# Product-key selection half a block earlier, input products early in the block, recurrent steps 13 behind

## The chip, the cores and the metric

One core of a Trainium2 chip runs the whole program. The metric is device microseconds of one execution; a time is the median of three runs. The engines, each with its own queue worked off in order, are TensorE (PE in the rows; PEld its weight loads), VectorE (DVE), ScalarE (ACT), GpSimd (POOL) and SyncE (SP), which issues the DMAs here.

## What is computed

Two layers on x (16 x 256 tokens, 256 wide). Layer 0: a mixture of experts conditioned on a second input, then a product-key memory. Layer 1: a recurrent cell along the 256 time steps, then attention and a second mixture. The change concerns the middle:

```python
q = xn @ w_q.T                      # two halves, 8 heads
s, i = top_k(q . keys, 8)           # per half and head, of 64 keys
scores, pk = top_k(sx + sy, 8)      # of the 64 pairs
o = gelu(x . key_in[idx]) * softmax(scores)
x1 = x + sum(o * key_out[idx])
xW = x1 @ Wx + b
step: a = xW[t] + h @ Wh            # four gates of 256
      c = sig(f) * c + sig(i) * tanh(g);  h = sig(o) * tanh(c)
```

## The kernel before

The product-key stage and the recurrence run in one loop (`peer_tensor`, `peer_scalar`, `peer_vector`, `peer_sync`), written out by hand: each engine's program is a list of calls, and semaphores hold one engine for another. The 4096 tokens are 32 blocks of 128 (8 time steps x 16 rows). A turn i of the loop works on several blocks at once, in 16 half-slots `jp` of TensorE, which are 8 slots k of the others. A turn is called by the block whose output it makes: "block i" is turn i.

- `gdense_tensor` (line 815): the dense products of block i+2 with all key_in rows; ScalarE puts gelu into G (823).
- The selection of block i+2. `sim_tensor` (845, 846) makes two products into PSUM banks 0 and 1; VectorE takes the 8 best and their places (`best_vector` 852, `place_vector` 859), their pairs (866, 867), the 8 best pairs (873, 881), splits the indices (888 to 891), matches (898) and gathers them into rows Z (`rows_vector`, 905 to 923); ScalarE takes Exp (928). TensorE transposes Z into bank 1 (`ztrans_tensor` 935), ScalarE copies it to R16 (943, 944), VectorE forms the low part of the weights (`ztrans_vector` 949, 950) and from R16 four groups of onehots per block (`onehot_vector` 958 to 964).
- For block i+1, `wgroup_tensor` (976) multiplies the onehots into weights per key, and `wgroup_vector` (985) puts them on G ("reweighting").
- For block i, `outmm_tensor` (995) multiplies G with key_out; `x1_vector` (1005) adds x.
- For block i-1, x1 is transposed (`x1_tensor` 1018, 1019), `xw_tensor` (1029) makes the input products xW in banks 0 and 1, `xw_vector` (1037) takes them out, and `xw_sync` writes them to DRAM (1041) and reads them back turned (1046) into `xWl`, eight steps deep.
- One recurrent step per slot: `seed_scalar` (1064) puts xW of the next step into PSUM, `step_tensor` (1056) adds h @ Wh, ScalarE and VectorE do the cell (1068 to 1086). In turn i, slot k, step t = 8i - 16 + k.

Banks 0 and 1 are shared: the second selection product waits until `ztrans_vector` has read bank 1, the transposes and the first product until `xw_vector` has read the input products. `xWl` is one buffer, so the reads of a block wait until the last block's seeds are used.

After the loop 16 steps are left (the "tail"). Behind each stands one transposition for the layer norm of the attention (`norm1_tensor`, 1290) and two products into an unused bank (1135).

Of the kernel before, what the change touches and what calls it, by code (L numbers as in the profile page):

```python
# [43 lines left out]
def build(nc, I, out):  # L44
# [4 lines left out]
    with ctx:  # L49
# [693 lines left out]
        def prep_vector(e):  # L743
# [28 lines left out]
            e.memset(xWl, 0.0)  # L772
# [21 lines left out]
        R16 = take(4, 64, dt=f16)  # L794
        xr = take(2, 256)
        x1 = take(2, 256)
        xWn, xWl = take(1024), take(8, 256)
# [140 lines left out]
        def ztrans_scalar(e, blk):  # L938
            tp = bank(1)[:, 0:384].rearrange("p (a b) -> p a b", a=3)
            e.wait_ge(s["z_tr"], blk + 1)  # L940
            if blk:
                e.wait_ge(s["xy"], 12 * blk)
            e.activation(R16[0:64, 0:3], tp[0:64, :, 0:64], ACT.Copy)
            e.activation(R16[64:128, 0:3], tp[64:128, :, 64:128], ACT.Copy).then_inc(s["zr"], 1)

        def ztrans_vector(e, blk):
            tp = bank(1)[:, 0:384].rearrange("p (a b) -> p a b", a=3)
            e.wait_ge(s["zr"], blk + 1)
            e.tensor_tensor(R16[0:64, 3], tp[0:64, 2, 0:64], R16[0:64, 2], ALU.subtract)
            e.tensor_tensor(R16[64:128, 3], tp[64:128, 2, 64:128], R16[64:128, 2], ALU.subtract).then_inc(s["zv"], 1)  # L950

        def onehot_vector(e, blk, r):
            b, n, t0 = r % 2, 4 * blk + r, 16 * r
# [4 lines left out]
            e.tensor_tensor(Y12[b][:, 1], iota_pairs(32), pairs(R16[:, 1, t0:t0 + 16], 32), ALU.is_equal).then_inc(s["xy"], 1)  # L958
            e.tensor_tensor(X[b], iota_pairs(128), pairs(R16[:, 0, t0:t0 + 16], 128), ALU.is_equal)  # L959
            e.wait_ge(s["xy"], 3 * n + 1)  # L960
            e.tensor_tensor(Y12[b][:, 0], Y12[b][:, 1], pairs(R16[:, 2, t0:t0 + 16], 32),
                            ALU.mult).then_inc(s["xy"], 1)
            e.wait_ge(s["xy"], 3 * n + 2)
            e.tensor_tensor(Y12[b][:, 1], Y12[b][:, 1], pairs(R16[:, 3, t0:t0 + 16], 32),
# [74 lines left out]
        def xw_sync(e, blk):  # L1039
# [3 lines left out]
            if blk:  # L1043
# [16 lines left out]
        def seed_scalar(e, t):  # L1060
            if t % 8 == 0:
                e.wait_ge(s["xwl"], 64 * (t // 8) + 64)
            e.wait_ge(s["gt"], t)
            e.activation(gate_ps, xWl[:, t % 8], ACT.Copy).then_inc(s["seed"], 1)  # L1064
# [22 lines left out]

        def step_of(i, k):
            t = 8 * i - 16 + k
            return range(t, t + 1) if t >= 0 else ()  # L1090

        def seed_of(i, k):
            t = 8 * i - 15 + k
            return range(t, t + 1) if 0 <= t < 8 * NBLK else ()

        def peer_tensor(e):
# [3 lines left out]
            for i in range(-3, NBLK):  # L1100
                past, mid, more = i >= 1, 0 <= i + 1 < NBLK, 0 <= i + 2 < NBLK
                for jp in range(16):
# [7 lines left out]
                    if more and jp == (6 if i == -2 else 0):  # L1110
                        if i == -2:
                            sim_tensor(e, 0, 0)
                        sim_tensor(e, i + 2, 1)
# [12 lines left out]
            x1_tensor(e, NBLK - 1)  # L1126
            xw_tensor(e, NBLK - 1, 0)
            xw_tensor(e, NBLK - 1, 1)
            for k in range(16):
                for t in step_of(NBLK, k):  # L1130
                    step_tensor(e, t)
                norm1_tensor(e, 2 * k, 2 + k % 4)
                if k < 15:
# [3 lines left out]
        def peer_scalar(e):  # L1137
            e.wait_ge(s["g_on"], 1)
            for i in range(-3, NBLK):
                past, mid, more = i >= 1, 0 <= i + 1 < NBLK, 0 <= i + 2 < NBLK  # L1140
                for k in range(8):
# [8 lines left out]
                    if past and k == 3:  # L1150
                        x1_scalar(e, i - 1)
                    if more and k == 7:
# [3 lines left out]
                    if more and k == 5:  # L1156
                        topk_scalar(e, i + 2)
                    if i == -2 and k == 2:
                        sim_norm_scalar(e, 0)
                    if k == 6 and 0 < i + 3 < NBLK:  # L1160
                        sim_norm_scalar(e, i + 3)
            x1_scalar(e, NBLK - 1)
            for k in range(16):
# [6 lines left out]
                norm1_scalar(e, 2 * k, 2 + k % 4)  # L1170

        def peer_vector(e):
            for i in range(-3, NBLK):
                past, mid, more, b = i >= 1, 0 <= i + 1 < NBLK, 0 <= i + 2 < NBLK, i + 2
                for k in range(8):
                    for t in step_of(i, k):
                        cell_vector(e, t)
                    if more:
                        if k in (1, 2):
                            place_vector(e, b, 4 * k - 4, 4 * k - 2)  # L1180
                        elif k == 3:
                            pairs_vector(e, b)
                        elif k == 4:
                            best2_vector(e, b, 0, 4)
                        elif k == 5:
                            split_vector(e, b)
                        elif k == 6:
                            match_vector(e, b)
# [8 lines left out]
                    if past and k == 5:  # L1197
                        xw_vector(e, i - 1)
                    if more:
                        if k == 0:  # L1200
                            best_vector(e, b, 0, 8)
# [1092 lines left out]
```

## Time and profile before

| what | value |
|---|---|
| median of 3 runs | 3052.31 us (3050.68 to 3053.47) |
| the profiled execution | 3050.78 us, span 3049.0 us |
| PE busy | 2860.4 us, 94% |
| DVE, ACT, POOL busy | 1922.5, 1192.5, 482.0 us |
| granted TensorE clock, mean | 0.977 |

The page divides the span into 40 slices. The loop fills the slices from about 0.38 to 2.02 ms. PE's busy time there is nearly the span, but this says little by itself: where the engine waits a moment in each step, as in the tail, the slices are still at 7 or 8 tenths. So the stages are read one by one, by windows and by the order in time of each engine's instructions.

### The profile page before, as it was taken

The page shows a single profiled execution, that of the slowest core. Times are in us where ns is not written, and L with a number is a line of the kernel's source. Part 1 is how long each engine was busy: PE and PEld are TensorE (multiplying, and loading weights), DVE is VectorE, ACT ScalarE, POOL GpSimd, SP SyncE. Part 2 cuts the span into 40 slices and gives each one's busy share as a digit, 9 for nine tenths or more (in the row PEclk, how much of TensorE's full clock was granted, in tenths as well). Part 3 has the DMA queues.
Part 4 walks back from the last instruction along what each step waited for, and adds up shares of the span by engine and source line. Part 5 has one row for each costly group of instructions (what it writes and reads, how often), then busy time and mean ns, then how long its engine had stood idle before and what let it go on. Part 6 is the DMA issues. An engine that isn't in the chain of part 4 may idle for free.

```text
span 3049.0 us, 72342 instructions
## 1 busy us (share of the span) xinstructions
PE 2860.4 (94%) x28562; PEld 2196.5 (72%) x28562; DVE 1922.5 (63%) x6594; ACT 1192.5 (39%) x2713; POOL 482.0 (16%) x615
## 2 busy tenths in 40 slices
PE   8889989999999999999999999768999849999998
PEld 4766478777777777777777776445666638999998
DVE  4543487777777777777777777355677654444443
ACT  1332233333333333333333333234555514555554
POOL 0773000000000000000000000022333303333333
PEclk9999989999999999999999999889999969999999
DMA  3336200111010111101010110111222132222222
GB/s 138 127 102 212 83 21 22 28 28 33 22 36 19 36 26 29 33 23 36 19 36 25 30 33 22 39 29 40 68 75 61 48 107 46 39 36 39 37 38 32
DMA packets 89825, 148.87 MB, mean 49 GB/s; under 512 B 17121, under 2 KB 72417, under 8 KB 86273
## 3 DMA queue, kind: packets, MB, share of 16 engines
q1 hardware_dynamic: 68896, 106.90, 12.5%
q0 software_dynamic: 20448, 37.32, 5.8%
q8 instruction: 228, 3.74, 0.5%
q14 instruction: 109, 0.89, 0.1%
q10 hardware_dynamic: 144, 0.03, 0.0%
HBM read 95.93 MB, written 48.27 MB: 47 GB/s over the span
## 4 chain that ended last, share of the span: by engine, by line
PE 81%; DVE 7%; issue 3%; POOL 3%; DMA 3%; ACT 2%; SPq 1%; POOLq 0%; DVEq 0%; ACTq 0%
PE ps L995 15%; PE ps L815 14%; PE ps L2005 8%; PE ps L2020 8%; PE ps L1056 8%; PE ps L976 4%; PE ps L1029 3%; PE ps L263 2%; PE ps L264 2%; PE ps L845 2%; PE ps L846 2%; PE ps L275 2%; POOL ys_scratch L474 2%; PE ps L1393 1%; PE ps L1497 1%
## 5 line engine op out<-in xcount | busy, mean ns | idle before, releaser
L815 PEld LDWEIGHTS ps<-arena 128*128 128x128 f32 x4096 | 538.0, 193 | 32.6 <-ACT arena L823 5.8
L995 PE MATMUL ps<-arena 128*128 128x256 f32 x2048 | 551.5, 393 | 1.0 <-DVE arena L1005 0.9
L815 PE MATMUL ps<-arena 128*128 128x128 f32 x4096 | 541.3, 276 | 5.3 <-ACT arena L823 5.2
L995 PEld LDWEIGHTS ps<-arena 128*128 128x128 f32 x2048 | 355.3, 190 | 161.8 <-issue 129.1
L823 ACT ACTIVATE arena<-ps 128x256 f32<-128x256 f32 x512 | 192.3, 382 | 466.0 <-PE ps L815 465.0
L1056 PE MATMUL ps<-arena 128*16 128x256 f32 x4096 | 272.2, 383 | 23.6 <-DVE arena L1086 23.1
L1738 POOL MEMSET arena<- 128x3072 f32 x1 | 2.7, 2658 | 1685.4 <-PE ps L995 1685.4
L2005 PE MATMUL ps<-arena 128*128 128x128 f32 x2272 | 267.3, 276 | 0.7 <-DVE arena L2077 0.7
L2005 PEld LDWEIGHTS ps<-arena 128*128 128x128 f32 x2272 | 261.3, 193 | 1.2 <-DVE arena L2077 1.1
L2020 PE MATMUL ps<-arena 128*128 128x256 f32 x1136 | 256.8, 379 | 0.0
L1077 DVE SCALAR_TENSOR_TENSOR arena<-arena 128x128 f32<-128x128 f32 x256 | 73.7, 288 | 275.8 <-ACT arena L1068 275.6
L1068 ACT ACTIVATE arena<-ps 128x256 f32<-128x256 f32 x256 | 97.9, 382 | 337.7 <-PE ps L1056 337.7
L2020 PEld LDWEIGHTS ps<-arena 128*128 128x128 f32 x1136 | 210.5, 190 | 25.7
L1464 DVE TENSOR_REDUCE arena<-ps 128x2 f32<-128x512 f32 (+1 forms) x192 | 156.0, 863 | 72.2 <-PE ps L1453 72.2
L1056 PEld LDWEIGHTS ps<-arena 128*16 128x16 f32 x4096 | 94.9, 96 | 139.4 <-issue 65.1
L2104 DVE TENSOR_TENSOR arena<-ps,arena 128x256 f32<-128x256 f32 x71 | 30.1, 425 | 224.9 <-PE ps L2020 224.9
L2137 POOL DMA_INDIRECT out<-arena x71 | 114.6, 1615 | 320.7 <-DVE arena L2110 317.7
L985 DVE TENSOR_TENSOR arena<-arena,ps 128x1024 f32<-128x1024 f32 x128 | 151.8, 1186 | 8.7 <-PE ps L976 8.5
L959 DVE TENSOR_TENSOR arena<-arena 128x2048 f16<-128x2048 f16 x128 | 155.5, 1215 | 0.0
L1064 ACT ACTIVATE ps<-arena 128x256 f32<-128x256 f32 x256 | 99.2, 388 | 119.4 <-DMA arena<-xw_scratch 112.3
L2039 ACT ACTIVATE arena<-ps,arena 128x128 f32<-128x128 f32 x142 | 57.2, 454 | 210.7 <-PE ps L1994 210.7
L2047 ACT ACTIVATE arena<-arena 128x2048 f32 x71 | 135.5, 1908 | 3.2 <-PE ps L2020 2.9
(286 smaller groups left out, 4712.3 us busy)
## 6 DMA issues: line engine op xcount, KB each, us to landing
xw_scratch<-arena SPq DMA_DIRECT2D x32, 512.0 KB, 2.6
arena<-xw_scratch SPq DMA_DIRECT2D x128, 128.0 KB, 4.2
arena<-in_W SPq DMA_DIRECT2D x16, 1024.0 KB, 5.2
arena<-ys_scratch SPq DMA_DIRECT2D x16, 512.0 KB, 5.1
xn_scratch<-arena SPq DMA_DIRECT2D x32, 129.0 KB, 2.6
arena<-in_xT SPq DMA_DIRECT2D x8, 512.0 KB, 8.5
arena<-in_kinT SPq DMA_DIRECT2D x1, 4096.0 KB, 17.0
arena<-in_xtb SPq DMA_DIRECT2D x32, 128.0 KB, 2.3
```

Source lines behind the costliest of these rows:

```text
L815: m = e.matmul(bank(b)[:, 128 * i:128 * i + 128], kin[:, k, 2 * jp + i, :], xcT[:, k, 128 * blk:128 * blk + 128], start=(k == 0), stop=(k ...
L823: e.activation(G[blk % 2][:, 2 * jp:2 * jp + 2, :], bank(2 + jp % 2)[:, 0:256].rearrange("p (a b) -> p a b", a=2), ACT.Gelu).then_inc(s["G ...
L959: e.tensor_tensor(X[b], iota_pairs(128), pairs(R16[:, 0, t0:t0 + 16], 128), ALU.is_equal)
L976: m = e.matmul(bank(4 + half)[:, 32 * q:32 * q + 32], X[b][p0:p0 + 64, q // 2, :, q % 2], Y12[b][p0:p0 + 64, i, q // 2, :, q % 2], start=( ...
L985: e.tensor_tensor(gv, gv, bank(4, 2).rearrange("p (g t j) -> p g j t", g=2, j=32), ALU.mult).then_inc(s["A"], 1)
L995: m = e.matmul(bank(7)[:, 0:256], G[blk % 2][:, j, :], kout[:, j, :], start=(j == 0), stop=(j == 31))
L1056: m = e.matmul(gate_ps[32 * g:32 * g + 16], hT_, Wh[:, k, 256 * g:256 * g + 256], start=False, stop=(k == 1), skip_group_check=True)
L1464: e.tensor_reduce(mx[q % 2][:, :, c, 4 * v + j:4 * v + j + n].rearrange("p b j -> p j b"), bank(j, n).rearrange("p (j b k) -> p j b k", b= ...
L2005: m = e.matmul(bank(b)[:, 128 * (f % 4):128 * (f % 4) + 128], Wb1[i][:, k, 128 * f:128 * f + 128], hb[i][:, k], start=(k == 0), stop=(k == 1))
L2020: m = e.matmul(bank(6 + i)[:, 0:256], hid[i][:, f], Wb2[i][:, f], start=(f == 0), stop=(f == 7))
L2047: e.activation(Wb2[n % 2].rearrange("p a b -> p (a b)").unsqueeze(1), Wr2[:, bass.ds(r, 1)], ACT.Copy).then_inc(s["a_w2"], 1)
L2137: e.indirect_dma_start(x2d, bass.IndirectOffsetOnAxis(ap=tok[:, n:n + 1], axis=0), yb[n % NX], None, compute_op=ALU.add).then_inc(s["acc"] ...
```

## The change

1. The loop starts at turn -2 and not at -3 (turn -3 had no work). The first half of the selection of block i+3 (products, best, place, pairs) now stands in the second half of turn i, the second half (best pairs to `ztrans_vector`) in slots 0 to 3 of the next turn. In turns from 1 on, TensorE's transposes and the first selection product stand in jp 6, the second product in jp 7. For block 0 the first half stands ahead of VectorE's loop.
2. The transposes of x1 and the two input products move from jp 6, 7 and 10 to jp 1, 3 and 4; `xw_vector` from slot 5 to slot 2.
3. Steps run 13 behind and not 16 (`LAG`): the tail has 13 steps. The input products of block 31 stand between its first steps; its 16 layer-norm transpositions start at slot 2, two per slot at first, and ten pairs of unused products stay.
4. `xWl` becomes three buffers of four steps, each filled by four DMAs of half the size, with semaphores per half; R16 becomes two.

```diff
-            e.memset(xWl, 0.0)
+            for h in range(3):
+                e.memset(xWl[h], 0.0)
...
-            if blk:
-                e.wait_ge(s["seed"], 8 * blk)
-            for g in range(4):
-                e.dma_start(xWl[32 * g:32 * g + 16], xwd[blk % 2, :, 256 * g:256 * g + 256].rearrange("(t b) n -> b t n", b=16)
-                            ).then_inc(s["xwl"], 16)
+            for h in range(2):
+                if blk >= 2:
+                    e.wait_ge(s["seed"], 8 * blk - 8 + 4 * h)
+                if blk:
+                    e.wait_ge(s[f"xwl{h}"], 64 * blk)
+                for g in range(4):
+                    e.dma_start(xWl[(2 * blk + h) % 3][32 * g:32 * g + 16],
+                                xwd[blk % 2, 64 * h:64 * h + 64, 256 * g:256 * g + 256].rearrange("(t b) n -> b t n", b=16)
+                                ).then_inc(s[f"xwl{h}"], 16)
...
+        LAG = 13
+        def turn_of(i):
+            return {-2: 14, -1: 10, 0: 8}.get(i, 6)
+        def norms_of(k):
+            return range(max(0, 2 * k - 4), max(0, 2 * k - 2)) if k < 7 else range(k + 3, k + 4)
...
-                    if past and jp == 6:
+                    if past and jp == 1:
                         x1_tensor(e, i - 1)
-                    if past and jp == 7:
+                    if past and jp == 3:
                         xw_tensor(e, i - 1, 0)
-                    if past and jp == 10:
+                    if past and jp == 4:
                         xw_tensor(e, i - 1, 1)
-                    if more and jp == 14:
+                    if more and jp == turn_of(i):
                         ztrans_tensor(e, i + 2)
-                    if jp == 15 and 0 < i + 3 < NBLK:
+                    if next_ and jp == turn_of(i):
                         sim_tensor(e, i + 3, 0)
+                    if next_ and jp == turn_of(i) + 1:
+                        sim_tensor(e, i + 3, 1)
...
+                        if k == 0:
+                            best2_vector(e, i + 2, 4, 8)
+                            place2_vector(e, i + 2)
                         elif k == 2:
+                            rows_vector(e, i + 2)
+                        elif k == 3:
+                            ztrans_vector(e, i + 2)
```

How the queues change is read from three places. Line numbers after the change are 1 to 6 higher in these functions.

TensorE, before: the end of a turn and the start of the next, from the transposes (935) to the second selection product (the second 845, 846); 1056 is a step.

```order
L935 MATMUL ps<-arena 128x128 x3
L995 MATMUL ps<-arena 128x256 x2
L815 MATMUL ps<-arena 128x128 x4
L845 MATMUL ps<-arena 128x512
L846 MATMUL ps<-arena 128x512
L1056 MATMUL ps<-arena 16x256 x8
L995 MATMUL ps<-arena 128x256 x2
L815 MATMUL ps<-arena 128x128 x4
L845 MATMUL ps<-arena 128x512
L846 MATMUL ps<-arena 128x512
```

TensorE, after: slot 3 of a full turn, from the group product of slot 2 (978) over the step of slot 3 (1062) to the second selection product.

```order
L978 MATMUL ps<-arena 128x32 x64
L1062 MATMUL ps<-arena 16x256 x8
L997 MATMUL ps<-arena 128x256 x2
L816 MATMUL ps<-arena 128x128 x4
L936 MATMUL ps<-arena 128x128 x3
L846 MATMUL ps<-arena 128x512
L847 MATMUL ps<-arena 128x512
L997 MATMUL ps<-arena 128x256 x2
L816 MATMUL ps<-arena 128x128 x4
L846 MATMUL ps<-arena 128x512
L847 MATMUL ps<-arena 128x512
```

A step no longer stands between the two selection products, and the first follows the transposes directly.

VectorE, before: from the last instruction of `rows_vector` (923) over cell and hidden (1077 to 1086), reweighting (985) and x1 (1005) to `ztrans_vector`.

```order
L923 COPY arena<-arena 128x128
L1077 SCALAR_TENSOR_TENSOR arena<-arena 128x128
L1079 SCALAR_TENSOR_TENSOR arena<-arena 128x64
L1084 SCALAR_TENSOR_TENSOR arena<-arena 128x64
L1086 STREAM_TRANSPOSE arena<-arena 128x2x32
L985 TENSOR_TENSOR arena<-arena,ps 128x2x32x16
L1005 TENSOR_TENSOR arena<-ps,arena 128x256
L949 TENSOR_TENSOR arena<-ps,arena 64x64
L950 TENSOR_TENSOR arena<-ps,arena 64x64
```

VectorE, after: the same piece, in slots 2 and 3.

```order
L924 COPY arena<-arena 128x128
L1083 SCALAR_TENSOR_TENSOR arena<-arena 128x128
L1085 SCALAR_TENSOR_TENSOR arena<-arena 128x64
L1090 SCALAR_TENSOR_TENSOR arena<-arena 128x64
L1092 STREAM_TRANSPOSE arena<-arena 128x2x32
L987 TENSOR_TENSOR arena<-arena,ps 128x2x32x16
L960 TENSOR_TENSOR arena<-arena 128x512
L961 TENSOR_TENSOR arena<-arena 128x2048
L963 TENSOR_TENSOR arena<-arena 128x512
L966 TENSOR_TENSOR arena<-arena 128x512
L951 TENSOR_TENSOR arena<-ps,arena 64x64
L952 TENSOR_TENSOR arena<-ps,arena 64x64
```

A group of onehots (960 to 966) now stands where x1 stood, ahead of `ztrans_vector`.

VectorE, after: turn -1, from the best of block 2 (853) to the last reweighting of block 0 (the second 987).

```order
L853 MAX arena<-ps 128x8 x16
L860 MAX_INDEX arena<-arena,ps 128x8 x2
L987 TENSOR_TENSOR arena<-arena,ps 128x2x32x16
L960 TENSOR_TENSOR arena<-arena 128x512
L961 TENSOR_TENSOR arena<-arena 128x2048
L963 TENSOR_TENSOR arena<-arena 128x512
L966 TENSOR_TENSOR arena<-arena 128x512
L860 MAX_INDEX arena<-arena,ps 128x8 x14
L867 CAST arena<-arena 128x2x8x8
L868 TENSOR_TENSOR arena<-arena 128x512
L987 TENSOR_TENSOR arena<-arena,ps 128x2x32x16
```

Before, the best, places and pairs of block 2 stood behind the last reweighting of block 0, in turn 0.

## Rows read from the trace of the kernel before

**Rows 1.** Windows: us; busy (count) PE, PEld, DVE, ACT, POOL; clock; DMA; GB/s.

```profile
520.00:1878.00 1358.00, 1357.35 (x16702) 1026.26 (x16695) 1011.20 (x4026) 508.67 (x1336) 0.00 (x0) 1.00 0.13 29
...
1921.00:1925.00 4.00, 3.80 (x21) 2.16 (x22) 2.48 (x7) 1.03 (x3) 0.00 (x0) 0.50 0.10 33
...
1966.00:1986.00 20.00, 15.27 (x150) 8.56 (x151) 9.64 (x40) 7.96 (x26) 0.00 (x0) 1.00 0.10 30
```

**Rows 2.** Timeline, PE, steady blocks: start, us, engine, line, operation, out<-in, count.

```profile
1002.18 0.49 PE L935 MATMUL ps<-arena 128*128 128x128 f32 x3
1002.51 1.03 PE L995 MATMUL ps<-arena 128*128 128x256 f32 x4
...
1008.03 1.05 PE L815 MATMUL ps<-arena 128*128 128x128 f32 x8
...
1011.51 1.05 PE L815 MATMUL ps<-arena 128*128 128x128 f32 x8
...
1860.91 0.97 PE L976 MATMUL ps<-arena 64*128 64x32 f16 x64
...
1864.65 1.88 PE L1029 MATMUL ps<-arena 128*128 128x512 f32 x4
...
1868.22 1.06 PE L1056 MATMUL ps<-arena 128*16 128x256 f32 x16
```

**Rows 3.** Timeline, DVE: a steady block, then block 30 (same columns).

```profile
1046.17 0.65 DVE L905 TENSOR_TENSOR arena<-arena 128x1024 f16<-128x1024 f16 x1
...
1050.02 0.29 DVE L1077 SCALAR_TENSOR_TENSOR arena<-arena 128x128 f32<-128x128 f32 x1
...
1055.48 0.23 DVE L950 TENSOR_TENSOR arena<-ps,arena 64x64 f16<-64x64 f32 x1
...
1903.28 0.29 DVE L1077 SCALAR_TENSOR_TENSOR arena<-arena 128x128 f32<-128x128 f32 x1 [2.44 <-ACT arena L1068]
...
1904.58 1.18 DVE L985 TENSOR_TENSOR arena<-arena,ps 128x1024 f32<-128x1024 f32 x1
1905.69 0.41 DVE L958 TENSOR_TENSOR arena<-arena 128x512 f16<-128x512 f16 x1
...
1907.94 1.22 DVE L1037 TENSOR_TENSOR arena<-ps,arena 128x1024 f32<-128x1024 f32 x1
1909.08 0.28 DVE L1077 SCALAR_TENSOR_TENSOR arena<-arena 128x128 f32<-128x128 f32 x1
```

**Rows 4.** Timeline, PE: first output product, block 30, tail, and the end of the tail.

```profile
443.28 1.03 PE L995 MATMUL ps<-arena 128*128 128x256 f32 x4
...
1879.67 1.06 PE L1056 MATMUL ps<-arena 128*16 128x256 f32 x16 [0.76 <-DVE arena L1086]
...
1966.47 1.06 PE L1056 MATMUL ps<-arena 128*16 128x256 f32 x16 [0.72 <-DVE arena L1086]
...
1969.52 1.06 PE L1056 MATMUL ps<-arena 128*16 128x256 f32 x16 [0.71 <-DVE arena L1086]
...
2016.55 1.11 PE L1290 MATMUL ps<-arena 128*128 128x128 f32 x4 [1.48 <-DVE arena L1086]
```

**Rows 5.** Waits of PE, 440 to 2120 us: us in total, times, longest.

```profile
PE ps L1056 <- DVE arena L1086: 23.1, 19, 7.6
```

**Rows 6.** Costliest groups: busy, mean ns | idle before, its releaser.

```profile
L1064 ACT ACTIVATE ps<-arena 128x256 f32<-128x256 f32 x256 | 99.2, 388 | 119.4 <-DMA arena<-xw_scratch 112.3
```

**Rows 7.** DMA issues: count, KB each, us to landing.

```profile
xw_scratch<-arena SPq DMA_DIRECT2D x32, 512.0 KB, 2.6
arena<-xw_scratch SPq DMA_DIRECT2D x128, 128.0 KB, 4.2
```

**Rows 8.** Timeline, DVE, before the first block.

```profile
390.97 1.15 DVE L852 MAX8 arena<-ps 128x8 f32<-128x64 f32 x8 [0.94 <-PE ps L846]
...
398.17 1.11 DVE L873 MAX8 arena<-arena 128x8 f32<-128x64 f32 x8
```

**Rows 9.** Timeline, SP queue, a steady block: the reads of the input products.

```profile
1046.08 1.74 SPq L1046 DMA_DIRECT2D arena<-xw_scratch  x4
```

More of the change, by code:

```diff
@@ L793, in build @@
         Z = take(3, 2, 64)
-        R16 = take(4, 64, dt=f16)
+        R16 = [take(4, 64, dt=f16) for _ in range(2)]
         xr = take(2, 256)
         x1 = take(2, 256)
-        xWn, xWl = take(1024), take(8, 256)
+        xWn, xWl = take(1024), [take(4, 256) for _ in range(3)]
         th, hs_ = take(64), take(64)
@@ L1099, in peer_tensor @@
             e.matmul(gate_ps, ident, Kc[:, 0, 0:256], start=True, stop=True).then_inc(s["g_on"], 1)
-            for i in range(-3, NBLK):
-                past, mid, more = i >= 1, 0 <= i + 1 < NBLK, 0 <= i + 2 < NBLK
+            for i in range(-2, NBLK):
+                past, mid, more, next_ = i >= 1, 0 <= i + 1 < NBLK, i + 2 < NBLK, i + 3 < NBLK
                 for jp in range(16):
@@ L1138, in peer_scalar @@
             e.wait_ge(s["g_on"], 1)
-            for i in range(-3, NBLK):
-                past, mid, more = i >= 1, 0 <= i + 1 < NBLK, 0 <= i + 2 < NBLK
+            for i in range(-2, NBLK):
+                past, more, next_ = i >= 1, i + 2 < NBLK, i + 3 < NBLK
                 for k in range(8):
@@ L1149, in peer_scalar @@
                         gdense_scalar(e, i + 2, 2 * k)
-                    if past and k == 3:
-                        x1_scalar(e, i - 1)
-                    if more and k == 7:
+                    if more and k == turn_of(i) // 2:
                         ztrans_scalar(e, i + 2)
@@ L1155, in peer_scalar @@
                         gdense_scalar(e, i + 2, 2 * k + 1)
-                    if more and k == 5:
-                        topk_scalar(e, i + 2)
+                    if past and k == 0:
+                        x1_scalar(e, i - 1)
                     if i == -2 and k == 2:
                         sim_norm_scalar(e, 0)
-                    if k == 6 and 0 < i + 3 < NBLK:
+                    if more and k == (5 if i == -2 else 1):
+                        topk_scalar(e, i + 2)
+                    if next_ and k == (5 if i == -2 else 2):
                         sim_norm_scalar(e, i + 3)
-            x1_scalar(e, NBLK - 1)
-            for k in range(16):
+            for k in range(LAG):
                 for t in step_of(NBLK, k):
@@ L1169, in peer_scalar @@
                     cell_scalar(e, t)
-                norm1_scalar(e, 2 * k, 2 + k % 4)
+                if k == 0:
+                    x1_scalar(e, NBLK - 1)
+                for n in norms_of(k):
+                    norm1_scalar(e, 2 * n, 2 + n % 4)
         def peer_vector(e):
-            for i in range(-3, NBLK):
-                past, mid, more, b = i >= 1, 0 <= i + 1 < NBLK, 0 <= i + 2 < NBLK, i + 2
+            best_vector(e, 0, 0, 8)
+            best_vector(e, 0, 8, 16)
+            place_vector(e, 0, 0, 16)
+            pairs_vector(e, 0)
+            for i in range(-2, NBLK):
+                past, mid, more, next_ = i >= 1, 0 <= i + 1 < NBLK, i + 2 < NBLK, i + 3 < NBLK
                 for k in range(8):
@@ L1196, in peer_vector @@
                         onehot_vector(e, i + 1, k // 2 + 1)
-                    if past and k == 5:
+                    if past and k == 2:
                         xw_vector(e, i - 1)
@@ L1219, in peer_vector @@
                     hidden_vector(e, t)
-                norm1_vector(e, 2 * k)
-                if k == 14:
-                    norm1_guess_vector(e, 0, EVEN)
+                if k == 1:
+                    xw_vector(e, NBLK - 1)
+                for n in norms_of(k):
+                    norm1_vector(e, 2 * n)
+                    if n == 14:
+                        norm1_guess_vector(e, 0, EVEN)
         def peer_sync(e):
```

101 lines of the change are left out of this document (50 added, 51 removed).

## The prediction

> **What bounds the kernel now.** I read the windows by stage first. In the blocks of the product-key stage TensorE is busy 1357.35 of 1358 us at a granted clock of 1.00 [rows 1]. From its first output product at 443.28 to the first step of block 30 at 1879.67 [rows 4], whatever only moves in TensorE's queue is therefore worth nothing, unless it opens a gap; a gap costs its whole length. After 1879.67 this turns round: the recurrence is a chain (step on TensorE, tanh on ScalarE, cell on VectorE, tanh, hidden, transpose) of 3.05 us from step to step, in which TensorE idles 0.71 [rows 4]. There a step taken away is worth 3.05 us, and a late seed stops everything: steps waited 23.1 us in all for the hidden state, 7.6 the longest [rows 5]. Behind these waits is the DMA of the input products: ScalarE idled 112.3 us before its seeds [rows 6]. In full blocks that idling is hidden by TensorE's queue; in blocks 30 and 31 and in the tail it is not.
>
> So I look in the full blocks for a new gap, and in the last 137 us for what is saved.
>
> **The change, term by term.** The sum stands against the profiled execution: 3050.78 us, of which the span is 3049.0. The median of the runs is 1.53 us higher.
>
> *1. Full blocks, the turned selection.* TensorE's instructions per block are the same. What is new is what the second selection product (jp 7) waits for. It needs bank 1 back, so it waits for `ztrans_vector`, as before. Before, that product stood in the next block, at jp 0, and VectorE split the weights ahead of its onehots. Now, as the order of VectorE shows, a group of onehots too stands between `rows_vector` and `ztrans_vector`, beside the cell and a reweighting; `xw_vector` stands ahead of `rows_vector`; and all of it is in the same block as the product that waits. I count both queues from the start of the last input product (jp 4):
>
> - TensorE to the second selection product: input product, output product, dense product 3.57 (1864.65 to 1868.22); group product, step, output, dense 3.74 (1860.91 to 1864.65); transposes 0.33 (1002.18 to 1002.51); and of the first selection product, one output and one dense product 3.48 (1008.03 to 1011.51, the same three) [rows 2]. Together 11.12 us.
> - VectorE: the input product ends after 1.88 [rows 2]; `xw_vector` takes 1.14 to the next instruction (1907.94 to 1909.08); `rows_vector` 3.85 (1046.17 to 1050.02); cell to reweighting, through both tanh, 1.30 (1903.28 to 1904.58); reweighting 1.11; onehots 2.25 (1905.69 to 1907.94); the two split instructions about 0.21 and 0.23 (the second is a row) [rows 3]. Together 11.97 us, and two signals between engines. I take 0.05 for each; so 12.07.
>
> The gap is 0.95 us a block, at least 0.8 without any signal cost, and 1.1 if TensorE also needs some 0.1 us to fill again. Nothing covers it: TensorE has one queue, and the steps and dense products stand behind the waiting one. The transposes themselves are met just in time: `rows_vector` ends 6.95 us after the input product starts (1.88 + 1.14 + 3.85 + 0.08 for the longer last copy), TensorE needs it at 7.31 (3.57 + 3.74). Blocks 2 to 28 have the full chain, 27 of them: 25.7. Block 1 has no step yet in these slots; there both paths are shorter and I keep 0.8. Sum **+26** (22 to 31). What is behind the gap moves by it and meets no new wait.
>
> The seeds are not late in these blocks. `xw_vector` ends 3.1 us after the input product starts (1.88 + 1.22); the write lands 2.6 later [rows 7], four reads take 1.74 to issue [rows 9] and the last lands up to 4.2 later [rows 7]: 11.6. ScalarE wants the seed behind the step of slot 4, that is at 12.07 + 1.72 for the second selection product + 1.06 for the step, 14.9 us. Three buffers of four steps take away the wait for the old seeds. That saves ScalarE's 112.3 us [rows 6], which in the full blocks TensorE did not feel: worth nothing there.
>
> *2. Before the first block.* The loop starts one block later, but that block was empty. New is that VectorE must choose half of block 2's keys (16 MAX, 16 MAX_INDEX, the pairs) ahead of the last reweighting of block 0, on which the first output product waits. The same work for block 0 ran from 390.97 to 398.17 [rows 8], 7.2 us with under 0.6 of waiting: 6.6. Its two products now come directly ahead of it, twice (loop turns -2 and -1); VectorE has little else to do while they run, 3.4 us for two products (of 1.7 each, in the 3.48 above). A part of that was waited for before; I take +5 of 0 to 6.9. TensorE has one selection product (1.7) fewer to do after it. 6.6 + 5 - 1.7 = **+10** (5 to 12). The larger memset of the input buffer (3072 columns for 2048) is within this.
>
> *3. Three steps more in full blocks*: 3 x 1.06 [rows 2] = **+3**.
>
> *4. The end.* Before: from 1878.91 (1879.67 less the wait of 0.76) to 2016.55 [rows 4], 137.6 us for 32 steps, 97.6 at 3.05. Now 29 steps remain, 88.5 at 3.05. What stands above 3.05 now:
>  - Block 30: three groups of onehots still stand in VectorE's queue ahead of the next cell. An odd slot's reweighting and onehot (1.11 + 2.25 [rows 3]) push the cell behind them, so a pair of slots takes about 8 us and not 6.1; with the input products and group products in slots 0 to 2 (4.2, 4.6, 5.5) the block needs 33 us, for 24.4 at 3.05.
>  - Block 31: two input products stretch slots 0 to 2 to 3.2, 4.6 and 4.6. The seed of slot 4 is then late: 5.0 us from the slot's step to the end of `xw_vector`, 2.6 write, 1.7 issues [rows 9], 3.2 landing of a half (an estimate between the 2.6 of the write and the 4.2 of a whole one [rows 7]), 1.3 through seed, tanh and hidden, is 13.8, where unstopped slots give 10.7. With about 2 us of half clock behind the gap the block needs 33.
>  - Tail: the input product of block 31 goes between the first steps: 4.6 for slot 0, 13.1 for slots 1 to 4, 24.4 for eight more: 42.
>
> Together 108, for 137.6: -29.6; I take **-28**, between -20 (landing 4.2, half clock after each gap) and -31 (landing 2.6, no half clock). What is gained is three steps (9 us) and most of the stops and of the half clock behind them.
>
> Sum: 10 + 3 + 26 - 28 = **+11**: 3061.8 for the profiled execution, **3063** against the median. Its own range is 3051 (5 + 3 + 22 - 31) to 3078 (12 + 3 + 31 - 20).
>
> **The rivals.**
>  - *A, faster: the split comes in time.* Place: the second selection product at jp 7; price 0 in place of 26; it decides at 11.12 us: if VectorE needs less than that from the input product on, nothing is lost. For it: the margin is 0.95 of 12, and MAX, tanh and cell overlap more than start-to-start distances from other slots may show. Against: every part is a measured distance on an in-order queue, and it needs a twelfth of them gone. Then 10 + 3 - 28 = -15: 3037.
>  - *B, slower yet: the halves of the input land late.* Place: the seed of slot 4 in every block. The issue of eight DMAs for four may hold the first half back; past a slack of about 3 us each further us costs 27 us. Against: the first four issues are as before and half the size. 1 us over: 3090.
>  - *C: the clock.* After its 7.6 us wait TensorE ran at a granted 0.50, its lower level [rows 1]. If a gap of 0.95 brought the same for 4 us, each block would lose 2 us more, 54 in all: 3117. Against: 0.71 us of idling in each 3.05 left the clock at 1.00 [rows 1]. The Trainium skill ("TensorE: Matmul & The Clock Gate", section "A second HAM failure mode: psum-queue depth-cycling") says that short idles between groups of matmuls, if frequent enough, make the clock swing between its levels; by it C would hold. The row of the tail speaks against that rule here, since idles as short and far more frequent did not lower it.
>
> **How the numbers follow.** My case has 0.72, A 0.18, B 0.06, C 0.04. A measurement of this kernel tells about 0.2%, 6 us, from no change. Of my case's range, 3051 to 3078, the stretch under 3058.4 is a quarter, less likely than the middle: 0.13 of all is within 0.2%, 0.02 under it. So faster 0.20, same 0.13, slower 0.67. The range must hold 8 in 10: my own range leaves out too much, so it goes down into A's, to 3038, and a little up, to 3080.
>
> **What would show it.** Right: in the profile after, TensorE's waits name the second selection product (now line 846) behind the second split instruction (line 952), 28 times at about 1 us; the blocks take about 1 us more than before; the first output product starts near 453; from block 30's first step to the end of the tail are about 109 us; ScalarE's idling before the seeds has nearly gone. Wrong: no such wait (then A); a wait of steps for seeds in every block (B); a granted clock under 1.00 in the blocks (C); or the first output product as early as 448 or as late as 460.

## The result, and the profile after

The changed kernel takes **3064.0 us** (median of 8 runs, 3062.73 to 3066.15) where the kernel before takes 3052.34 (8 runs, 3049.78 to 3053.47): a ratio of 1.0040, with a 95% interval of 1.0029 to 1.0051. It is slower, by 11.7 us. The profiled execution after took 3065.12 us with a span of 3063.3; before it was 3049.0, so the two profiles differ by 14.3.

First the waits. The waits of TensorE, and of ScalarE ahead of the seeds (line 1070), between 440 and 2130 us:

```profile
PE ps L846 <- DVE arena L952: 24.5, 27, 0.9
PE ps L1062 <- DVE arena L1092: 10.0, 13, 2.4
...
ACT ps L1070 <- DMA arena<-xw_scratch: 5.7, 3, 2.7
```

The first line is new: 27 times TensorE's second selection product (846) waits 0.9 us for the second instruction of `ztrans_vector` (952). The steps' waits have shrunk from 23.1 us to 10.0 [rows 5], and the seeds' idling from 112.3 to 5.7 [rows 6]. So a small wait that comes back in every block has been added, and a few large ones at the end have gone.

Next the stages, by windows of after (us; busy of PE, PEld, DVE, ACT, POOL; granted clock; DMA share; GB/s). The second window is the end: from the first step of block 30 to the last transposition of the tail.

```profile
520.00:1878.00 1358.00, 1333.51 (x16279) 1001.83 (x16272) 985.82 (x3934) 508.14 (x1308) 0.00 (x0) 1.00 0.09 28
...
1926.23:2031.48 105.25, 90.85 (x952) 53.69 (x951) 53.62 (x174) 34.93 (x106) 4.01 (x8) 1.00 0.17 52
```

And the same end of the kernel before:

```profile
1878.91:2016.55 137.64, 105.34 (x1018) 60.94 (x1019) 59.30 (x193) 39.05 (x119) 4.01 (x8) 0.92 0.16 39
```

In the blocks TensorE was busy 1357.35 of 1358 us [rows 1]; now 24.5 us are missing, at the same granted clock of 1.00. The end has shrunk from 137.64 to 105.25 us, and its clock has gone from a mean of 0.92 to 1.00.

The time line of TensorE after: the first group product and the first output product (978, 997), the selection's transposes of two blocks (936), the piece around the gap, the x1 transposes (1020, with 1021 behind it) up to the next step, and the end.

```profile
420.76 1.04 PE L978 MATMUL ps<-arena 64*128 64x32 f16 x64 [6.02 <-DVE arena L966]
...
453.91 1.13 PE L997 MATMUL ps<-arena 128*128 128x256 f32 x4 [0.64 <-DVE arena L987]
...
557.02 0.49 PE L936 MATMUL ps<-arena 128*128 128x128 f32 x3
...
606.88 0.49 PE L936 MATMUL ps<-arena 128*128 128x128 f32 x3
...
998.54 1.88 PE L1031 MATMUL ps<-arena 128*128 128x512 f32 x4
...
1008.76 1.05 PE L816 MATMUL ps<-arena 128*128 128x128 f32 x8
1010.73 1.10 PE L846 MATMUL ps<-arena 128*128 128x512 f32 x2 [0.91 <-DVE arena L952]
1011.66 1.02 PE L847 MATMUL ps<-arena 128*128 128x512 f32 x2
...
1038.78 0.33 PE L1020 MATMUL ps<-arena 128*128 128x128 f32 x1
...
1039.15 1.06 PE L1062 MATMUL ps<-arena 128*16 128x256 f32 x16
...
1959.67 1.06 PE L1062 MATMUL ps<-arena 128*16 128x256 f32 x16
...
1980.94 1.06 PE L1062 MATMUL ps<-arena 128*16 128x256 f32 x16 [2.42 <-DVE arena L1092]
...
1990.10 1.06 PE L1062 MATMUL ps<-arena 128*16 128x256 f32 x16
...
2031.48 0.71 PE L1319 MATMUL ps<-arena 128*128 128x128 f32 x4 [1.48 <-DVE arena L1092]
```

These rows split the difference:

| stretch | before | after | difference |
|---|---|---|---|
| up to the first output product | 443.28 | 453.91 | +10.6 |
| from there to the first step of block 30 | 1435.6 | 1472.3 | +36.7 |
| from there to the end of the tail | 137.6 | 105.2 | -32.4 |

Together +14.9 at the end of the tail, and +14.3 over the whole span. (Before, the rows are those of [rows 4], with 1878.91 for the first step of block 30 less its wait.) A block takes 49.86 us from transpose to transpose (557.02 to 606.88). Before it took 48.58, from the transposes at 1002.18 [rows 2] to the next ones in the same time line, at 1050.76:

```profile
1050.76 0.49 PE L935 MATMUL ps<-arena 128*128 128x128 f32 x3
```

The chain on VectorE that TensorE waits for at 1010.73, in VectorE's time line of the same block: `xw_vector` (1039), the start of `rows_vector` (906), cell (1083), reweighting (987), onehots (960) and `ztrans_vector` (951, 952).

```profile
1000.46 1.22 DVE L1039 TENSOR_TENSOR arena<-ps,arena 128x1024 f32<-128x1024 f32 x1 [1.66 <-PE ps L1031]
1001.60 0.68 DVE L906 TENSOR_TENSOR arena<-arena 128x1024 f16<-128x1024 f16 x1
...
1005.48 0.28 DVE L1083 SCALAR_TENSOR_TENSOR arena<-arena 128x128 f32<-128x128 f32 x1
...
1006.77 1.18 DVE L987 TENSOR_TENSOR arena<-arena,ps 128x1024 f32<-128x1024 f32 x1
1007.87 0.41 DVE L960 TENSOR_TENSOR arena<-arena 128x512 f16<-128x512 f16 x1
...
1010.13 0.21 DVE L951 TENSOR_TENSOR arena<-ps,arena 64x64 f16<-64x64 f32 x1
1010.35 0.23 DVE L952 TENSOR_TENSOR arena<-ps,arena 64x64 f16<-64x64 f32 x1
```

Both paths start with the last input product at 998.54. VectorE is done at 1010.58, 12.04 us later. TensorE would be ready at 1009.65 (the dense product before, 1008.76, and its usual 0.89 to the next), 11.11 us later. At first VectorE waits 1.66 us for the input product itself; from `xw_vector` (1000.46) on it idles only once, 0.32 us for the tanh.

### The profile page after: what moved, and what is told of

Same layout as the page of the kernel before. It is cut to its first block, busy times and chain, and to the rows that moved or that the text cites. A ratio compares the mean times of both kernels' runs of the same rounds, so it can differ in the third digit from the quotient of the medians.

```text
span 3063.3 us, 72493 instructions
## 1 busy us (share of the span) xinstructions
PE 2861.7 (93%) x28542; PEld 2193.1 (72%) x28542; DVE 1922.5 (63%) x6596; ACT 1203.1 (39%) x2713; POOL 481.6 (16%) x615
## 4 chain that ended last, share of the span: by engine, by line
PE 75%; DVE 15%; issue 3%; POOL 2%; ACT 2%; DMA 2%; SPq 0%; POOLq 0%; DVEq 0%; ACTq 0%
PE ps L997 13%; PE ps L816 12%; PE ps L2034 8%; PE ps L2049 8%; PE ps L1062 7%; PE ps L1031 4%; PE ps L978 3%; DVE arena L909 2%; PE ps L263 2%; PE ps L264 2%; PE ps L275 2%; POOL ys_scratch L474 1%; PE ps L1526 1%; PE ps L1422 1%; PE ps L846 1%
## 5 line engine op out<-in xcount | busy, mean ns | idle before, releaser
L978 PE MATMUL ps<-arena 64*128 64x32 f16 x8192 | 123.7, 174 | 12.4 <-DVE arena L966 12.4
```

The source lines that it names most:

```text
L978: m = e.matmul(bank(4 + half)[:, 32 * q:32 * q + 32], X[b][p0:p0 + 64, q // 2, :, q % 2], Y12[b][p0:p0 + 64, i, q // 2, :, q % 2], start=( ...
```

## The experiments

The theory was that the gap at the second selection product costs the blocks about 1.15 us each, that the end has gained some 30 us, and that both are independent. The rivals were that the gap only covers another wait that takes its place once it is gone (the seeds, the transposes, VectorE as a whole), and that the gain at the end comes from the smaller lag and not from the input buffers. All times are medians; the ratio is to the kernel before, run on the same chip in the same job. The first four kernels share one job (before: 3051.71, 13 runs), the last four another (before: 3051.30, 9 runs).

| kernel | built on | median, us | ratio, 95% interval |
|---|---|---|---|
| split first | after | 3033.06 | 0.9934 (0.9921 to 0.9948) |
| rows first | after | 3040.20 | 0.9965 (0.9953 to 0.9977) |
| split later | after | 3100.06 | 1.0160 (1.0145 to 1.0176) |
| half selection later | after | 3060.90 | 1.0030 (1.0019 to 1.0042) |
| buffers alone | before | 3038.99 | 0.9958 (0.9944 to 0.9971) |
| lag 16 | split first | 3036.73 | 0.9952 (0.9938 to 0.9965) |
| x1 between | split first | 3029.96 | 0.9930 (0.9917 to 0.9944) |
| onehots early | x1 between | 3028.00 | 0.9922 (0.9908 to 0.9935) |

### Split first: take the wait away

In turns with an x1 (`past`), `ztrans_vector` moves from behind the onehots of slot 3 to behind the hidden state, ahead of the reweighting.

```diff
                     for t in step_of(i, k):
                         hidden_vector(e, t)
+                    if more and past and k == 3:
+                        ztrans_vector(e, i + 2)
...
-                        elif k == 3:
+                        elif k == 3 and not past:
                             ztrans_vector(e, i + 2)
```

> The changed kernel, but in blocks from 1 on VectorE's slot 3 runs ztrans_vector directly behind the hidden state, ahead of the reweighting and the group of onehots. Theory (the second selection product waits for the split, which stands last in VectorE's chain of 12 us): the wait goes, 27 times 1.15 us and a little of block 1, about 31 us: 3033 us (3029 to 3038), below the kernel before, and no wait of the second product over 0.2 us is left. Rival 1 (the second product waits for something else that ends at the same time, its input or its bank's other readers): no change, 3064. Rival 2 (the onehots that now come 0.4 us and ScalarE's copy later stop the group product instead): half the gain at most, 3048 or more.

It took 3033.06 us: 31 less than the changed kernel, and faster than the kernel before. In the time line of TensorE the second selection product now starts 0.89 us behind the dense product, with no wait:

```profile
558.93 0.49 PE L936 MATMUL ps<-arena 128*128 128x128 f32 x3
...
607.66 0.49 PE L936 MATMUL ps<-arena 128*128 128x128 f32 x3
...
1049.11 1.05 PE L816 MATMUL ps<-arena 128*128 128x128 f32 x8
1050.00 1.02 PE L846 MATMUL ps<-arena 128*128 128x512 f32 x2
```

A block takes 48.73 us (558.93 to 607.66), 1.13 less than after. 27 of them are 30.5 us, which is nearly the whole gain (31 by the medians, 30 by the ratios to the kernel before, as the changed kernel ran in another job). Nothing took the wait's place: both rivals fall. So the gap was the cost of the change, and without it the change is worth 19 us (0.9934).

### Rows first: shorten the other way

`rows_vector` goes ahead of `xw_vector`, so that the 3.85 us of the rows run beside TensorE's products and not behind the last one.

```diff
+                    if more and k == 2:
+                        rows_vector(e, i + 2)
                     if past and k == 2:
                         xw_vector(e, i - 1)
...
-                        elif k == 2:
-                            rows_vector(e, i + 2)
```

> The changed kernel, but in slot 2 rows_vector runs ahead of xw_vector, so that the 3.85 us of gathering run while the last input product is still being made. Theory (the chain begins with the input product and its removal from the banks): VectorE idles 1.66 us there today, so the split comes about 1.0 to 1.5 us earlier, and the wait of about 1.1 us in 27 blocks nearly goes: 3034 to 3042 us. The input products leave 2 to 2.5 us later, for which the seeds have some 3 us of room. Rival 1 (the wait hangs on the onehots alone, not on what stands ahead of the cell of slot 3): no change, 3064. Rival 2 (the seeds come late in every block): 3064 or more, with waits of steps in every block.

It took 3040.20 us, within what was expected. Its TensorE time line still has a small gap, too short to be listed as a wait:

```profile
1047.78 1.05 PE L816 MATMUL ps<-arena 128*128 128x128 f32 x8
1048.82 1.10 PE L846 MATMUL ps<-arena 128*128 128x512 f32 x2
1049.75 1.02 PE L847 MATMUL ps<-arena 128*128 128x512 f32 x2
```

From the dense product to the selection product it is 1.04 us for 0.89, and the product itself takes 0.93 (1048.82 to 1049.75) for the 0.86 of an unhindered one: 0.22 a block, 6 us over 27 blocks. That is most of the 7 us by which this kernel stands behind split first. Such a rest is seen only by comparing starts.

### Split later: double the suspected cost

Two unused reductions into a spare tile, 1.19 us together by their starts in this kernel's trace, stand ahead of `ztrans_vector`. They add work; nothing is left out. (The line that makes the tile is not shown.)

```diff
                         elif k == 3:
+                            if past:
+                                e.tensor_reduce(junk[:, 0:8], prf, AX.X, ALU.add)
+                                e.tensor_reduce(junk[:, 8:16], prf, AX.X, ALU.add)
                             ztrans_vector(e, i + 2)
```

> The changed kernel with two reductions of 128 x 512 numbers, unused, ahead of ztrans_vector in blocks from 1 on; each should hold VectorE about 0.6 us. Theory (VectorE's chain sets the second selection product, with no slack left): every block grows by the 1.2 us in full, 27 or 28 times: 3064 + 33 = 3097 us (3092 to 3102), the wait of the second product about 2.1 us. Rival (something else holds the product, the split only ends near it): less than half of that, under 3080.

It took 3100.06 us, 36 more than the changed kernel. The waits of its TensorE (the lines are one higher):

```profile
PE ps L847 <- DVE arena L953: 57.8, 28, 2.1
```

The wait grew from 0.9 to 2.1 us, by what VectorE got to do, and 28 blocks of 1.19 are 33 us, as much as lies between the two profiled executions (3065.12 and 3098.14); the other 3 us of the medians stay open. The place is so critical that each nanosecond there counts 28 times.

### Half selection later: the prologue

In turn -1 the first half of block 2's selection moves behind the onehots, so that it no longer stands ahead of block 0's last reweighting. (The condition `i != -1` is added in two places, of which one is shown.)

```diff
-                    if next_:
+                    if next_ and i != -1:
                         if k == 4:
                             best_vector(e, i + 3, 0, 8)
...
+                    if i == -1 and k == 7:
+                        best_vector(e, 2, 0, 8)
+                        best_vector(e, 2, 8, 16)
+                        place_vector(e, 2, 0, 16)
+                        pairs_vector(e, 2)
```

> The changed kernel, but in loop turn -1 VectorE chooses the first half of block 2's selection behind the last reweighting of block 0 and the first onehots of block 1, not ahead of them. Theory (the half selection ahead of the reweighting holds the first output product back): that product starts at 446 to 448 and not at 453.9; block 0 then waits some 2.7 us for its second group of onehots, so 3 to 7 us are gained: 3059 (3057 to 3061). Rival (the late start is the half clock and the idling of TensorE ahead of it, whatever VectorE's order): no change, 3064 within 1.

It took 3060.90 us (3059.85 to 3066.20): 3.1 less than the changed kernel by the medians, as the theory had it, but against the kernel before its interval (1.0019 to 1.0042) overlaps that of the changed kernel. The trace shows less. TensorE's time line:

```profile
448.67 1.03 PE L997 MATMUL ps<-arena 128*128 128x256 f32 x4
...
463.74 0.96 PE L978 MATMUL ps<-arena 64*128 64x32 f16 x64 [3.27 <-DVE arena L966]
...
466.17 1.91 PE L816 MATMUL ps<-arena 128*128 128x128 f32 x8
...
471.66 0.49 PE L936 MATMUL ps<-arena 128*128 128x128 f32 x3
...
1980.62 1.91 PE L1062 MATMUL ps<-arena 128*16 128x256 f32 x16 [2.50 <-DVE arena L1092]
```

The first output product starts 5.2 us earlier (448.67 for 453.91), as the moved work would have it. But 15 us later a group product waits 3.27 us for its onehots, and the products behind it run slowed (1.91 for 1.05). The transposes of the next block come at 471.66; in the changed kernel they come at 472.01. In this execution the moved work only moved the wait. It was the slowest of the seven (3066.20), in part because the clock fell at the end (1980.62, see below), so what the others keep is not seen: the gain of the medians is not shown. The mechanism was a miss all the same: a late start of one product was taken for the cost of the stage.

### Buffers alone: what the end owes to them

The kernel before, with only the three input buffers of four steps, their half-size reads and a seed wait per half.

```diff
-            if blk:
-                e.wait_ge(s["seed"], 8 * blk)
-            for g in range(4):
...
+            for h in range(2):
+                if blk >= 2:
+                    e.wait_ge(s["seed"], 8 * blk - 8 + 4 * h)
...
-            if t % 8 == 0:
-                e.wait_ge(s["xwl"], 64 * (t // 8) + 64)
+            if t % 4 == 0:
+                e.wait_ge(s[f"xwl{t // 4 % 2}"], 64 * (t // 8) + 64)
```

> The kernel before with one part of the change alone: three input buffers of four steps, filled by eight DMAs of half the size, and no wait for the last block's seeds. Theory (most of what the end gains is not the three steps but the stops behind late seeds): the stop in the tail goes (4.3 us and some 2 of half clock), and in blocks 30 and 31 the first half arrives about 2 us sooner: 8 to 14 us gained, 3040 us (3037 to 3044). Rival (the end gains by the early input products and the lag; the buffers alone only move the wait): within 4 us of before, 3048 to 3054.

It took 3038.99 us, 12 less than the kernel before. From block 30's first step (1878.17) to the end of the tail (2004.49) it needs 126.3 us, 11.3 less than the 137.6 of before, which is nearly all of it. The stop that was 7.6 us [rows 5] has become 4.44, and the piece between the blocks and the tail (1942.38 to 1955.71) takes 13.3 us:

```profile
1915.28 1.91 PE L1061 MATMUL ps<-arena 128*16 128x256 f32 x16 [4.44 <-DVE arena L1091]
...
1942.38 1.06 PE L1061 MATMUL ps<-arena 128*16 128x256 f32 x16
...
1955.71 1.06 PE L1061 MATMUL ps<-arena 128*16 128x256 f32 x16
```

Behind that stop the granted clock is 0.50, the lower level, in the window of this kernel:

```profile
1916.00:1920.00 4.00, 4.00 (x19) 2.54 (x12) 1.56 (x6) 1.03 (x3) 0.00 (x0) 0.50 0.10 33
```

A second stop, in the tail of the kernel before, is gone in this one:

```profile
1991.44 1.21 PE L1056 MATMUL ps<-arena 128*16 128x256 f32 x16 [4.31 <-DVE arena L1086]
```

So the buffers give 11 of the 32 us at the end. The others must come from the early input products, the lag and the last product between the steps, together.

### Lag 16: what the three steps are worth

Split first, with the steps 16 behind and one layer-norm transposition behind each step of the tail, as before.

```diff
-        LAG = 13
+        LAG = 16
...
-            return range(max(0, 2 * k - 4), max(0, 2 * k - 2)) if k < 7 else range(k + 3, k + 4)
+            return range(k, k + 1)
```

> The kernel of e1 (split first) with the steps 16 behind again: 16 steps in the tail, one layer-norm transposition behind each. Theory (a step costs 3.05 us in the tail and 1.06 in TensorE's full queue, and the lag of 13 makes the seeds of blocks 30 and 31 late by 1 to 2.5 us each): 3033 + 6 - 3 = 3036 us (3034 to 3039), without waits of ScalarE for the reads of the input products. Rival (each step out of the tail gains its 3 us in full, and the stops weigh nothing): 3042.

It took 3036.73 us, 3.7 more than split first by the medians and 4.1 more against the kernels before of the two jobs; the intervals overlap, so the size is not sure. Three steps fewer in the tail should be worth 9 us at 3.05 each, less the 3 they cost in the blocks. Part of it is given back: ScalarE's waits for reads do not appear in this kernel at all, and the longest wait of its steps is the tail's own 0.7:

```profile
PE ps L1062 <- DVE arena L1092: 10.1, 15, 0.7
```

With 13 behind, the seeds come due earlier against their reads and steps stop 1.04 and 2.42 us.

The trace divides the gain of the end. Block 30's first step and the last transposition of the tail in this kernel:

```profile
1891.20 1.06 PE L1062 MATMUL ps<-arena 128*16 128x256 f32 x16
...
2002.75 1.12 PE L1321 MATMUL ps<-arena 128*128 128x128 f32 x4 [1.49 <-DVE arena L1092]
```

The end takes 111.6 us: 14.8 less than with the buffers alone (126.3), and 6.3 more than in the changed kernel (105.25). So of the 32.4 us the buffers give 11.3, the place of the input products 14.8 and the lag 6.3, of which the blocks take 3 back. Of the 14.8, some 8 are the piece between the blocks and the tail: 13.3 us in buffers alone, while with block 31's input products between the steps the changed kernel's steps follow each other at 3.05 to 3.26 us, but for one of 4.61. These parts are read from one execution each; the place of the input products was not tried alone.

### x1 between: two transposes in another place

In the changed kernel the x1 transposes stand between the group product and the step, where they hold TensorE for 0.37 us (1038.78 to 1039.15). This kernel is split first with them ahead of the group product, between dense and output product, as before.

```diff
+                    if past and jp == 0:
+                        x1_tensor(e, i - 1)
                     if mid and jp % 4 == 1:
                         wgroup_tensor(e, i + 1, jp // 4)
-                    if past and jp == 1:
-                        x1_tensor(e, i - 1)
```

> The kernel of e1 with the two transposes of x1 in jp 0, between a dense and an output product, and not behind the group product ahead of a step. In the trace of the changed kernel they hold TensorE 0.37 us there, in the trace of before 0.22. Theory (what stands before and behind them sets their price): 28 or 29 times 0.15 us, 4 us: 3029 (3027 to 3031), a block of 48.6 and not 48.7 us. Rival (the 0.15 are of the group product or of the step and stay): 3033.

It took 3029.96 us, 3.1 less than split first by the medians (2.7 against the kernels before of the two jobs); the intervals overlap. The trace shows it surely. TensorE's time line:

```profile
1021.72 0.27 PE L1020 MATMUL ps<-arena 128*128 128x128 f32 x1
...
1021.94 1.03 PE L997 MATMUL ps<-arena 128*128 128x256 f32 x4
```

They hold it for 0.22 us (1021.72 to 1021.94), and a block takes 48.58 us (555.46 to 604.04, by the same transposes as above) for 48.73: the period of the kernel before.

### Onehots early: the first group product

One call moved: in turn -2 block 0's first onehots follow its `ztrans_vector` at once and do not stand last in the turn.

```diff
                             ztrans_vector(e, i + 2)
+                            if i == -2:
+                                onehot_vector(e, 0, 0)
...
-                    if more and k == 7:
+                    if more and k == 7 and i > -2:
                         onehot_vector(e, i + 2, 0)
```

> The kernel of e7 with the first group of onehots of block 0 directly behind its split, in turn -2, ahead of the half selection of block 1. Theory (VectorE bounds the way to the first output product; the onehots fill time in which it waits for selection products): TensorE's stop of 6.0 us ahead of the first group product goes, and the first output product starts about 2 us sooner, at 451 to 453: 2 us gained on e7 (1 to 3), 3027. Rival (VectorE's order there is worth nothing, as TensorE's wait reappears at the next group of onehots): within 1 us of e7.

It took 3028.00 us (3026.31 to 3028.81). TensorE's time line:

```profile
426.15 1.04 PE L978 MATMUL ps<-arena 64*128 64x32 f16 x64 [5.97 <-DVE arena L966]
...
450.85 1.60 PE L997 MATMUL ps<-arena 128*128 128x256 f32 x4 [0.16 <-DVE arena L987]
```

The first group product starts at 415.45 without its 6.02 us wait, but a wait of 5.97 stands before the second. The first output product comes at 450.85, 1.9 us before that of x1 between (452.79). Its median is 2.0 us lower, but its interval overlaps, and the two profiled executions stand the other way round (3028.81 and 3026.27), so x1 between and this one are not told apart. Either beats both the kernel before and the change: 0.9922 (0.9908 to 0.9935) is 23 us under the kernel before by the medians.

## Why the prediction was right

**The verdict and its mechanism.** 3063 us was forecast and 3064.0 measured; slower had 0.67. The deciding step, the second selection product that waits for a split which now has a group of onehots ahead of it, is in the trace where it was put, 27 times at 0.9 us, and split first shows that it is the whole cost: without it the kernel is 31 us faster. With the split in time rival A forecast 3037; split first took 3033.

**The gap, +26, measured +31.** Both paths were right to a few hundredths: 11.12 forecast and 11.11 found on TensorE, 11.97 without signals and 12.04 on VectorE. What was undersized is what lies around them. The end of the split at 1010.58 reaches TensorE's next product at 1010.73, 0.15 us where 0.05 was taken, for which no row stood. The first product after the gap takes 0.93 us to the next one (1010.73 to 1011.66) where 0.86 is usual, 0.07 more. So the gap is 1.08 and costs 1.15 us, just above the upper bound that was given (1.1, and 31 for the sum). The list of waits understates it: 0.91. 28 waits were named and 27 are listed: in block 1 the gap is too short for the list. From its transposes to the next it takes 47.92 us, and 47.60 in split first, so 0.3 where 0.8 was kept.

**Transposes of x1, not in the sum, +4.** The period grew by 1.29 us on average (27 blocks), of which 1.15 is the gap. The rest is their new place between group product and step, 0.15 by x1 between; 27 blocks make 4 us. "TensorE's instructions per block are the same" was true, but their cost by place is not, and x1 between shows it.

**The prologue, +10, measured about +8.** The first output product came at 453.91, forecast near 453. Of the 10.6 us, 0.5 were there before the stage began (its first dense products start at 381.48, and at 380.98 before), and 1.7 come back with the selection product that is no longer left to do. VectorE's waits are in part at another place than the prediction has them. For the two selection products VectorE idles 1.33 and 1.46 us, and 4.08 us ahead of them for ScalarE's copy of the transposes (0.21 in the kernel before), which the prediction doesn't name. VectorE's time line after:

```profile
439.49 0.22 DVE L951 TENSOR_TENSOR arena<-ps,arena 64x64 f16<-64x64 f32 x1 [4.08 <-ACT arena L945]
...
441.28 1.15 DVE L853 MAX8 arena<-ps 128x8 f32<-128x64 f32 x8 [1.33 <-PE ps L847]
443.89 1.15 DVE L853 MAX8 arena<-ps 128x8 f32<-128x64 f32 x8 [1.46 <-PE ps L847]
```

So the size of this term came out near, its +5 of waiting partly for another reason. Half selection later adds that the date of this product isn't a price by itself: with it 5.2 us earlier, the next transposes were only 0.35 us earlier.

**Three steps more in the blocks, +3.** The 36.7 us of the blocks are 27 times 1.29 (34.8), 0.3 in block 1, less 1.7, and 3.2 for three steps at 1.06; 0.1 is left.

**The end, -28, measured -32.4.** Block 30 took 33.4 us (1926.23 to 1959.67; 33 forecast), block 31 30.4 (to 1990.10; 33 forecast), the tail 41.4 (to 2031.48; 42 forecast). Block 31 was missed on two counts: the half reads land sooner than the 3.2 us estimated, and the clock stayed at the upper level, where 2 us of the lower one were taken. The second is luck of this execution: at the same step, behind 2.50 us, the clock of half selection later fell (a mean of 0.62 from 1980.6 to 1985.0) and the next step came 4.48 us later and not 3.05; so it did in split first, behind 2.51 us. The time lines of SyncE's queue and of ScalarE:

```profile
1975.62 3.60 SPq L1051 DMA_DIRECT2D arena<-xw_scratch  x8
...
1979.70 0.39 ACT L1070 ACTIVATE ps<-arena 128x256 f32<-128x256 f32 x1 [2.66 <-DMA arena<-xw_scratch]
```

From the first read's issue to the seed it is 4.08 us, where 1.7 of issues and 3.2 of landing make 4.9. The page's group of these DMAs gives the landing of one:

```profile
arena<-xw_scratch SPq DMA_DIRECT2D x256, 64.0 KB, 2.7
```

That is 2.7 us for 64 KB, nearer to the write's 2.6 than to the 4.2 of a read of 128 KB [rows 7].

**The sum.** By what its terms measured it should have been +15, not +11: the gap 5 and x1 4 more, the end 4 and the prologue some 1.5 less, and 0.5 from ahead of the stage. The two profiled executions show +14.3, the medians +11.7. Before, the profiled execution was 1.6 under the median of 8, and after it is 1.1 over it. So that the median came within 1 us of the forecast is partly luck, as misses of opposite sign cancelled; the places that the prediction named and their signs are not.

**The rivals.** A was excluded by the 0.93 us between the two ends (12.04 and 11.11). B did not occur: ScalarE idles for reads three times, 5.7 us. C did not: the clock stays at 1.00 in the blocks, where TensorE stops 1.08 us every 49.86, and in this execution's tail. The Trainium skill ("TensorE: Matmul & The Clock Gate", section "A second HAM failure mode: psum-queue depth-cycling") expects short frequent idles to make the clock swing; no run here shows that for stops of this length and frequency.

## What to carry to other kernels

When a stage turns by half a block, write out the two paths that meet at each wait, from one common instruction, with distances from start to start; here that found the one place, and moving two short instructions on VectorE ahead of 3.4 us of other work turned a loss of 12 us into a gain of 19. Price a short gap at the engine that is always busy by the starts around it and not by the listed wait, and add the cost of where an instruction stands even if the count of instructions stays the same. Work ahead of the first block is judged by the first product behind it that never waited, not by the first that starts earlier.

## What was not expected of the hardware

- A wait that the list shows as 0.91 us cost 1.15: 1.08 from start to start beyond the usual 0.89, and 0.07 in the first product behind it. In rows first a gap of 0.22 by the same measure is not listed at all.
- Two 128 by 128 transposes hold TensorE 0.22 us between a dense and an output product and 0.37 between a group product and a step.
- Stops of TensorE and the clock behind them differ: after 2.42 us at 1980.94 the step behind took its usual 1.06, and the whole end ran at a granted 1.00; after 4.44 (buffers alone) the clock read 0.50, and after 3.27 (half selection later) dense products took 1.91 for 1.05. The length of the stop alone does not decide: in one execution of onehots early the clock fell after 2.27 us (a mean of 0.59 from 1912 to 1916) and stayed at 1.00 after 2.40 (1944.8 to 1949). What else does is not settled by these runs.
